# Moving four DRAM copies of a weight half behind the last store of the first tile, in an RWKV-6 layer with a gated FFN

### What does this kernel compute?

```python
def _L0_attn_ref(x, ...):                       # B=16, L=2048, H=1024
    shifted = jnp.pad(x, ((0, 0), (1, 0), (0, 0)))[:, :L]
    delta = shifted - x
    x5 = jnp.tanh((x + delta * x0_mu) @ x0_w.T).reshape(B, L, 5, LR)
    mix = jnp.einsum('blnr,hnr->blnh', x5, x2_w.reshape(H, 5, LR)) + x_bias
    r_mu, w_mu, k_mu, v_mu, g_mu = (mix[:, :, i, :] for i in range(5))
    r = (x + delta * r_mu) @ r_w.T
    wv = jnp.tanh((x + delta * w_mu) @ w_w1.T) @ w_w2.T + w_b2
    k = (x + delta * k_mu) @ k_w.T
    v = (x + delta * v_mu) @ v_w.T
    g = (x + delta * g_mu) @ g_w.T
    ...
    o = _chunk_rwkv6(r_, k_, v_, -exp(w_), bonus)   # chunks of 32, state 128x256 per head
    on = groupnorm(o)
    return (on * (g * jax.nn.sigmoid(g))) @ o_w.T

def _L0_ffn_ref(x, w_gate, w_up, w_down):       # hidden size 3072, int32 weights / 127
    h = jax.nn.silu(x @ wg.T) * (x @ wu.T)
    return h @ wd.T

xn = _layernorm(x, axis=-1)
s = _L0_attn_ref(xn, ...)
g = _silu(_L0_ffn_ref(xn, ...))
x = x + s * g
```

### What was edited?

In the first tile, SP issues the four copies of the second down half after all four stores instead of between the first and the second. In other tiles `keep_wd` does nothing.

```diff
@@ -437,14 +437,14 @@
             load_res(it, 2)
             load_res(it, 3)
             store_out(it, 0)
-            for g in range(4):
-                keep_wd(it, 1, g)
             store_out(it, 1)
             if nxt:
                 keep_ring(it + 1, 0)
                 keep_ring(it + 1, 1)
             store_out(it, 2)
             store_out(it, 3)
+            for g in range(4):
+                keep_wd(it, 1, g)
         for t in range(NST):
             e.wait_ge(d_out[t], 16 * (N_MT + t // 3))
```

### What does the profiler show before the change?

The page is one execution under the profiler, slowest core; times in us unless marked ns, Lnnn a source line. Parts: engine busy times, 40 slices in busy tenths (PEclk is TensorE's granted clock), DMA queues, the critical chain, the costliest instruction groups (busy, mean ns, idle before and its releaser), DMA issues.

```text
span 1707.0 us, 26676 instructions; the slowest of 8 cores (1689.8 to 1707.0 us)
## 1 busy us (share of the span) xinstructions
PE 1672.1 (98%) x9318; PEld 782.9 (46%) x9318; DVE 1087.8 (64%) x1847; ACT 484.1 (28%) x811; POOL 193.3 (11%) x405
## 2 busy tenths in 40 slices
PE   7999899999999999999999999999999999999998
PEld 4444443445444444444544445444554445544454
DVE  5565664657657576565775757648576484764756
ACT  2143211333114321143211432115311243211411
POOL 3121301112011120100100011000110001100000
PEclk9999899999999999999999999999999999999999
DMA  9999899978699687997347963556535464354312
GB/s 177 178 170 207 162 225 193 192 141 232 144 187 204 166 240 196 208 229 261 125 131 185 232 242 124 168 164 220 190 123 176 135 227 154 124 185 172 125 67 106
DMA packets 78833, 302.61 MB, mean 177 GB/s; under 512 B 10671, under 2 KB 15088, under 8 KB 73328
## 3 DMA queue, kind: packets, MB, share of 16 engines
q0 software_dynamic: 26912, 94.19, 34.1%
q10 hardware_dynamic: 25776, 124.85, 21.0%
q1 hardware_dynamic: 26016, 81.87, 13.7%
HBM read 346.82 MB, written 44.04 MB: 229 GB/s over the span
## 4 chain that ended last, share of the span: by engine, by line
PE 87%; DMA 7%; DVE 3%; DVEq 1%; issue 1%; POOL 1%; ACT 0%; SPq 0%; POOLq 0%; ACTq 0%
PE PB L1264 20%; PE PB L1269 19%; PE PB L1389 8%; PE PB L1378 7%; PE PB L1568 6%; PE PB L1545 6%; PE PB L1421 5%; DMA sb_wd<-kept_wd 3%; PE PB L1490 3%; PE PB L1506 3%; PE PB L1297 2%; DMA out<-sb_xin 2%; DMA sb_wd<-w_fd 1%; PE PB L1476 1%; PE PB L1327 1%
## 5 line engine op out<-in xcount | busy, mean ns | idle before, releaser
L1264 PE MATMUL PB<-sb_xnT,sb_gu 128*128 128x512 bf16 x1536 | 366.2, 381 | 1.5 <-ACT sb_xnT L756 0.4
L1269 PE MATMUL PB<-sb_xnT,sb_gu 128*128 128x512 bf16 x1536 | 363.8, 380 | 0.0
L939 DVE SCALAR_TENSOR_TENSOR sb_xin<-PB,sb_xb,sb_dT 128x512 bf16<-128x512 f32 x320 | 218.1, 744 | 169.3 <-PE PB L1297 160.5
L692 ACT ACTIVATE sb_scr<-PB 128x512 bf16<-128x512 f32 x192 | 113.8, 597 | 519.2 <-PE PB L1269 499.1
L1269 PEld LDWEIGHTS PB<-sb_xnT,sb_gu 128*128 128x128 bf16 x1536 | 150.6, 98 | 182.2 <-issue 1.8
L1264 PEld LDWEIGHTS PB<-sb_xnT,sb_gu 128*128 128x128 bf16 x1536 | 140.3, 98 | 189.1 <-issue 42.2
L871 DVE SCALAR_TENSOR_TENSOR sb_hall<-PB,sb_scr 128x512 bf16<-128x512 f32 x192 | 130.6, 684 | 105.7 <-ACT sb_scr L692 105.7
L1389 PE MATMUL PB<-sb_wd,sb_hall 128*128 128x512 bf16 x768 | 177.8, 379 | 10.5 <-DMA sb_wd<-kept_wd 6.3
L1378 PE MATMUL PB<-sb_wd,sb_hall 128*128 128x512 bf16 x768 | 178.2, 381 | 0.0
L701 ACT ACTIVATE sb_wc<-PB 128x512 bf16<-128x512 f32 x64 | 38.2, 597 | 319.6 <-PE PB L1389 319.6
L1389 PEld LDWEIGHTS PB<-sb_wd,sb_hall 128*128 128x128 bf16 x768 | 73.7, 98 | 100.2 <-issue 15.0
(11 more groups left out here) (162 smaller groups left out, 1699.1 us busy)
## 6 DMA issues: line engine op xcount, KB each, us to landing
sb_gu<-w_gu POOLq DMA_DIRECT2D x106, 512.0 KB, 13.9
sb_gu<-kept_gu ACTq DMA_DIRECT2D x86, 512.0 KB, 5.0
sb_wd<-kept_wd ACTq DMA_DIRECT2D x56, 768.0 KB, 7.3
sb_ring<-kept_ring ACTq DMA_DIRECT2D x34, 1024.0 KB, 6.6
sb_xin<-x SPq DMA_DIRECT2D x48, 512.0 KB, 7.3
kept_gu<-sb_gu SPq DMA_DIRECT2D x24, 512.0 KB, 8.2
sb_ring<-w_g POOLq DMA_DIRECT2D x20, 512.0 KB, 14.5
sb_ring<-w_v POOLq DMA_DIRECT2D x16, 512.0 KB, 15.9
```

Of the source, the lines that this page charges most:

```text
L692: e.activation(out=sb_scr[:, p, :], in_=GB[p][:], func=AF.Silu, bias=0.0, scale=INV127).then_inc(a_silu, 1)
L939: e.scalar_tensor_tensor(out=sb_xin[:, p, c, :], in0=PM[j][:], scalar=sb_xb[:, n, c:c + 1], in1=sb_dT[:, c, :], op0=ALU.add, op1=ALU.mult) ...
L1264: e.matmul(GB[p][:], sb_gu[:, sl, 0, c, :], sb_xnT[:, c, :], start=(c == 0), stop=(c == NC - 1))
L1269: i = e.matmul(UB[p][:], sb_gu[:, sl, 1, c, :], sb_xnT[:, c, :], start=(c == 0), stop=(c == NC - 1))
```

### How long did it take before?

| | us |
|---|---|
| time, median of 3 runs (lowest to highest) | 1724.65 (1712.74 to 1868.48) |
| profiled execution, its own time | 1708.59 |
| its span on the slowest core (others from 1689.8) | 1707.0 |
| TensorE busy | 1672.1 (98%) |
| VectorE / ScalarE / GpSimd busy | 1087.8 / 484.1 / 193.3 |
| mean granted clock, slowest core | 0.993 |
| SP issues the four copies of the second down half | 216.4 to 218.1 |
| SP issues the stores of parts 1, 2, 3 of tile 0 | 234.68, 245.36, 252.19 |
| SP issues the first replication of x5 for tile 1 | 253.97 |

### What did the forecast say?

TensorE, busy for 98% of the span, was taken to set the time. A 6 us gain against 13 us lost gave +7 us, which from about 1715 us made 1722 us, range 1706 to 1742.

### What happened to the run time?

Slower: a run takes 0.58% more time than it did.

| | before | after |
|---|---|---|
| median of 20 runs, us | 1712.99 | 1723.06 |
| lowest | 1710.39 | 1718.99 |
| profiled span of the slowest core (core 0 before, core 3 after) | 1707.0 | 1719.7 |
| spans of all cores | 1689.8 to 1707.0 | 1709.6 to 1719.7 |
| TensorE busy | 1672.1 | 1671.6 |

The ratio of after to before is 1.0058, 95% interval [1.0046, 1.0071]: about 10 us slower, well clear of the measurement's uncertainty. (A few of the 20 runs on each side lie far above the others; the ratio leaves them out.) TensorE does the same work in both, so the time is idle time and slow matmuls.

The account below looks back on a forecast made before the run.

Parts of the forecast that it names:

- The second store's wait: Tile 1, VectorE's first mixing step: its wait for the second store, which idles TensorE 3.31 us, goes; about 18 us free.
- The forecast gain: Start of tile 1: removing 3.31 us idle and about 2.7 us of slow matmuls behind it gains 6 us.
- The replications would be late: Tile 1, mix round r: replications of x5 behind the copies land at 283 us; TensorE, needing them at 273, stands about 10.
- TensorE's need: Mix round at 278.96 us before; with the 6 us won, TensorE needs the replications of x5 at 273.
- The fourth store: SP's queue, in front of the copies: issued at 252.19 us before, forecast to be down at about 257.
- The copies were given 24.5 us: SP's queue behind the fourth store: 3.1 MB at about 128 GB/s take 24.5 us, landing at 281.
- The slow matmuls behind the wait: TensorE behind the stall at 273 us: loses some 3 us to slow matmuls.
- The sum: Whole kernel: 6 us gained, 13 us lost to the stall and slow matmuls, +7 us in all.
- a base of its own: Whole kernel: about 1715 us before the change, from times at 1712.74 and 1724.65 with one far above.
- The case of 1709 us: Whole kernel: casts leave the queue more room, only the gain stays, about 1709 us; faster given 0.01, within 2% 0.94.
- The case of over 2% slower: Copies take 37 us, later mix rounds stall too, some 35 to 40 us more, 1757 us; chance of slower 0.05.

### Why was the prediction right in its mechanism and its time, and wrong in its direction against the recorded base?

The main cause of the measured outcome: the four copies (3.1 MB) stand directly in front of the replications of x5 on SP's queue, and TensorE waits 12.68 us on the slowest core (10.3 to 14.5 on all) for these small transfers at the mix round for r in tile 1. With the copies put behind the replications, nothing else changed, no core waited there and the kernel took 0.9973 of the time before instead of 1.0058; with half of the copies behind them the wait was 0 to 3.3 us and the ratio 0.9982; with the copies on ScalarE's queue, issued 10 us earlier, it was 0.9957. That an earlier moment alone does not do it shows in a kernel that issued them 20 us earlier on SP's queue, in front of the third store: TensorE still waited 7.7 to 9.6 us, and the ratio was 1.0017.

- **The second store's wait would go: right.** The prediction said that the store, freed of the copies ahead of it, lands long before VectorE overwrites its buffer. The wait of 3.31 us is gone and so are the slow matmuls behind it, 2.6 us (3.55 and 2.63 us for two groups of eight that take 1.83 and 1.73 otherwise). The forecast gain was 6 us. With the copies behind the replications only this gain is left: on the slowest core of before the stretch from TensorE's part 2 of tile 0 to the r projection took 65.9 us instead of 71.9, and the whole kernel gained 0.27% [0.08%, 0.47%], about 5 us. With the copies on ScalarE's queue it was 0.43% [0.22%, 0.63%], about 7 us. What the forecast left out is that only four of the eight cores had this wait; on the others nothing to 1.4 us was to be won.
- **The replications would be late: right.** TensorE's need was forecast for 273 us. After, TensorE came to it at 289.02 - 12.68 = 276.3, which is 273.0 when the 3.35 us are taken off by which this execution ran late before the change acts. The replications were forecast for 283 us and let TensorE go at 288.9, or 285.5 by the same count. That this is so near is in part luck, for the terms in it were off and cancelled. The fourth store was forecast down at 257 and landed at 255.54 + 10.0 = 265.5 (262 by the same count), 5 us later than forecast. The copies were given 24.5 us, 3.1 MB at the 128 GB/s at which two stores had landed before; the last of them landed 25.9 us after its issue at 258.7, at 284.6, which is 19 us behind the store. The replication that TensorE waited for came 4 us behind them, where 2 were forecast. The stall was thus 12.68 us where 10 were forecast.
- **The slow matmuls behind the wait: over-sized for the slowest core.** 3 us were forecast, 3.12 - 1.83 = 1.3 us measured there: only the first group of eight ran slowly, while after 3.31 us idle in the kernel before two groups did. Over all eight cores the loss is 1.3 to 2.9 us (the stretch named above less its wait and less the 65.9 to 66.1 us that it takes without one), so 3 us is the upper end of it.
- **The sum: right in sign, somewhat small.** Forecast -6 + 13 = +7 us. The terms measured in the two traces are -3.3 - 2.6 + 12.7 + 1.3 = +8.1 us, which agrees with the +8.2 us counted to the r projection. The runs give 10 us. The rest of the span, behind the r projection, took 1411.2 to 1416.7 us by core in the profiled execution of before (mean 1414.5) and 1414.9 to 1419.6 after (mean 1417.5). So up to 3 us more arise there; their cause is open, and the kernel with the copies behind the replications shows nearly as much (mean 1417.2).
- **The step that failed was the last one, the base that the sum was put on.** The prediction put its +7 us on 1715 us, a base of its own between the low times, and came to 1722 us; after measured 1723.06. But the time of before then stood at 1724.65, the median of three runs, and beside it 1722 reads as 0.2% faster, while the kernel is slower by 0.46% to 0.71%. With 20 runs the base is 1712.99, so a lower base than the median of three was sound, and 1715 was still 2 us too high. That 1722 fell about 1 us from the measured time is luck: the base was 2 us too high and the sum 3 us too small (+7 for a measured +10). The sum said slower; the time that was forecast did not, since it was never set against that median of before. A forecast of a few microseconds has to be said as a difference, since two of the three times lay 12 us apart and the third far above them.
- **The range's edges.** The case of 1709 us, in which the casts leave SP's queue more room and only the gain stays, did not come: the queue was faster than reckoned (19 us for the copies and not 24.5), but far from fast enough. The gain alone is seen only with the copies on another queue or behind the replications, at 1704 to 1707 us. The case of over 2% slower, with later mix rounds waiting too, did not come: there is one wait for a replication in the whole span.

The queue's part fits what the Trainium skill says in "DMA: Bandwidth & Descriptors", section "Queues, rings and completion order": each DMA engine serves its queue rows in turn, packet by packet, and takes the descriptors of one ring in ring order. The numbers here agree: the eight replications issued first took a median of 26.1 us behind the copies on the same queue and 18.1 us beside them on another, 4.7 us with the copies behind them.

### What carries over to other kernels?

When a bulk transfer is moved on a queue, look at what comes behind it at the new place as well as at what it leaves, and reckon the bytes in front of the next small transfer that an engine waits for against the queue's measured pace (here 19 us from the fourth store's landing to that of the last of 3.1 MB, 23 us to the awaited replication). A copy that nobody needs for 60 us belongs behind the small urgent transfers, in a stretch where the queue is otherwise empty, or on a queue that carries nothing urgent. State a small effect as a difference to the kernel before, not only as a time.

### What did the runs show of the hardware?

- The eight replications of 32 KB issued first landed in a median of 4.7, 18.1 or 26.1 us: with 3.1 MB of copies behind them on their queue, with the same copies on ScalarE's queue, and behind the copies on their own. Changing the queue took away 8 us, not all 21.
- The length of a wait did not set what the low clock behind it cost. After waits of 10.3 to 14.5 us (the changed kernel, eight cores) TensorE lost 1.3 to 2.9 us in slow matmuls; after waits of 3.3 to 4.1 us (the kernel before, four cores) it lost 2.7, 0.1, 1.8 and 1.8 us. On the core that lost 0.1 us, after 3.63 us idle, the matmuls behind the wait ran at their usual pace (1.89 us for eight in the timeline, granted clock 1.00).
